# A graph network's edge sums with chunks that cross tile borders: 784 gathers a sum in place of 832

## The edit

The sorted records are laid out without a border at each tile: all tiles together fill 784 chunks, and a chunk may hold the end of one tile and the start of the next. A (chunk, tile) pair is a slot; there are 784 + 48 = 832 of them, and the products, routes and adds go by slots. A route's weight is set to 0 outside its tile. The tiles are ordered by size, the smallest first, so that it is known ahead how far the chunks can be behind the slots. Each slot's rank, tile, place in the ring and bounds are worked out on the chip. The gathered rows have one ring of 56 chunks in place of two buffers of 16; GpSimd waits once per two gathers.

```diff
-CHUNKS = (E + NT * (P - 1 + RUN - 1)) // P
+CHUNKS = -(-(E + NT * (RUN - 1)) // P)
+SLOTS = CHUNKS + NT - 1
-STEPS = CHUNKS // GB
+STEPS = SLOTS // GB
+RING = 56
...
+                s(dve.tensor_scalar(tile_size_wide[0:NT, :], psum[0:NT, 3, 64:64 + P], float(RUN - 1), None, ALU.add))
+                s(dve.scalar_tensor_tensor(size_order[0:NT, :], psum[0:NT, 3, 0:NT], 64.0, columns[0:NT, 0:NT], ALU.mult, ALU.add))
+                s(dve.scalar_tensor_tensor(own_order[0:NT, :], psum[0:NT, 3, 64:65], 64.0, part[0:NT, :], ALU.mult, ALU.add))
+                s(dve.tensor_scalar(smaller[0:NT, :], size_order[0:NT, :], own_order[0:NT, 0:1], 0.0, ALU.is_lt, ALU.add,
+                                    accum_out=rank[0:NT, :]))
+                dve.tensor_scalar(rank_hot[0:NT, :], columns[0:NT, 0:NT], rank[0:NT, 0:1], None, ALU.is_equal).then_inc(tiles_ordered, 1)
+                dve.wait_ge(tiles_ordered, RANKS_KNOWN)
+                dve.wait_ge(counts_made, RANKED_TILES)
...
+                def order_slots():
+
+                    s(dve.tensor_copy(end_i[:], end_of_rank[:, 0:NT]))
+                    s(dve.tensor_scalar(end_i[:], end_i[:], 7, None, ALU.logical_shift_right))
+                    s(dve.tensor_tensor(last_slot[:], end_i[:], columns[:, 0:NT], ALU.add))
+                    s(dve.tensor_copy(rank_tile_i[:], rank_tile_f[:]))
+                    s(dve.memset(rise[:], 0.0))
+                    s(dve.tensor_copy(rise[:, 0, :], size_of_rank[:, 0:NT]))
+                    for f, of in ((1, rank_tile_f), (2, size_of_rank)):
+                        s(dve.tensor_tensor(rise[:, f, 0:NT - 1], of[:, 1:NT], of[:, 0:NT - 1], ALU.subtract))
+                    wide = [P, SLOT_COLUMNS, NT]
+                    s(dve.tensor_tensor(passed, slot_no[:].unsqueeze(2).to_broadcast(wide), last_slot[:].unsqueeze(1).to_broadcast(wide), ALU.is_gt))
+                    s(dve.tensor_reduce(slot_rank[:], passed, AX.X, ALU.add))
+                    for f in range(3):
+                        s(dve.tensor_tensor(passed_of, passed, rise[:, f, :].unsqueeze(1).to_broadcast(wide), ALU.mult))
+                        s(dve.tensor_reduce(slot_values[:, f, :], passed_of, AX.X, ALU.add))
+                    s(dve.tensor_tensor(chunk_of_slot[:], slot_no[:], slot_rank[:], ALU.subtract))
...
+                    if g == MAP_AT:
+                        order_slots()
...
+            @block.gpsimd
+            def _(pool):
+                for b in range(7):
+                    pool.indirect_dma_start(
+                        slot_rows[:, b, :], None, by_chunk,
+                        bass.IndirectOffsetOnAxis(ap=slot_chunk[:, b:b + 1].bitcast(U32), axis=0)).then_inc(slot_rows_in[b // 4], 16)
...
+                    s(dve.scalar_tensor_tensor(weight[:, start:end], lo[:, start:end], part[:, 0:1], weight[:, start:end], ALU.is_le, ALU.mult))
+                    dve.scalar_tensor_tensor(weight[:, start:end], hi[:, start:end], part[:, 0:1], weight[:, start:end],
+                                             ALU.is_gt, ALU.mult).then_inc(weights_made, 1)
...
+                got = here("got", [P, RING, D])
...
+                def landed_by(first):
+
+                    return (GB * (first + GSEM - 1) + GB - 1) // (GB + 1) // GSEM
+
+                def first_slot_after(q):
+
+                    return next(first for first in range(0, SLOTS, GSEM) if landed_by(first) >= q)
...
                 @block.gpsimd
                 def _(pool):
-                    for n in range(STEPS):
-                        u = n % 2
-                        for g in range(GROUPS_OF):
-                            if n >= 2:
-                                pool.wait_ge(pairs_summed, ((n - 2) * GB + (g + 1) * GSEM) // 2)
+                    for q in range(CHUNKS // GSEM):
+                        for half in range(2):
+                            first = q * GSEM + half * (GSEM // 2)
+                            last_user = first + GSEM // 2 - 1 - RING + (NT - 1)
+                            done = last_user // 2 + 1 if first >= RING else 0
+                            if q >= 8:
+                                done = max(done, first_slot_after(q - 8) // 2 + 1)
+                            wait(pool, pairs_summed, done)
                             pool.sem_inc(dma_open, 1)
-                            for j in range(g * GSEM, (g + 1) * GSEM):
+                            for c in range(first, first + GSEM // 2):
                                 pool.indirect_dma_start(
-                                    got[:, u, j, :], None, rows,
...
+                                    got[:, c % RING, :], None, rows,
+                                    bass.IndirectOffsetOnAxis(ap=source[:, c:c + 1].bitcast(U32), axis=0)
+                                ).then_inc(gathered[q % 8], 16)
...
                             pe.wait_ge(routed, n * GROUPS_OF + g + 1)
-                            pe.wait_ge(gathered[u][g], (uses + n // 2 + 1) * (16 * GSEM))
+                            first = n * GB + g * GSEM
+                            for q in range(asked[0], landed_by(first) + 1):
+                                pe.wait_ge(gathered[q % 8], gathered_after(q))
+                            asked[0] = landed_by(first) + 1
+                            _, at = nc.values_load_multi_w_load_instructions(
+                                slot_ring[0:1, first:first + GSEM], engines=(mybir.EngineType.PE,), min_val=0, max_val=RING - 1,
+                                skip_runtime_bounds_check_because="the ring's places are below its size")
                             for j in range(g * GSEM, (g + 1) * GSEM):
                                 c = n * GB + j
                                 if c % 2 == 0 and c >= 2 * BANKS:
                                     pe.wait_ge(added, c - 2 * BANKS + 3)
-                                ins = pe.matmul(sums_of(c), route[:, u, j, :], got[:, u, j, :], start=True, stop=True)
+                                ins = pe.matmul(sums_of(c), route[:, u, j, :], row(got, at[j % GSEM]), start=True, stop=True)
```

More of the change, by code:

```diff
@@ L38 @@
 GSEM = 4
-STEPS = CHUNKS // GB
+STEPS = SLOTS // GB
+RING = 56
+SLOT_COLUMNS = -(-SLOTS // P)
 BANK = 512
@@ L225, in build @@
             base_hi, base_lo = (of[:].bitcast(BF16)[:, 0:EJ] for of in (src_i, dst_i))
-            nchunk_i = here("nchunk_i", [P, NT], I32)
-            nchunk, upto, first = here("nchunk", [P, NT]), here("upto", [P, NT]), here("first", [P, NT])
+            tile_size, size_of_rank, end_of_rank, first_of_rank = (here(w, [P, TP]) for w in ("tile_size", "size_of_rank", "end_of_rank", "first_of_rank"))
+            own_order, rank = here("own_order", [P, 1]), here("rank", [P, 1])
+            tile_first = here("tile_first", [P, 1])
+            end_i, last_slot = here("end_i", [P, NT], I32), here("last_slot", [P, NT])
+            rank_tile_f, rank_tile_i = here("rank_tile_f", [P, TP]), here("rank_tile_i", [P, TP], I32)
+            rise = here("rise", [P, 3, NT])
+            slot_values = here("slot_values", [P, 3, SLOT_COLUMNS])
+            slot_rank, chunk_of_slot, ring_no = (here(w, [P, SLOT_COLUMNS]) for w in ("slot_rank", "chunk_of_slot", "ring_no"))
+            slot_lo, slot_hi = here("slot_lo", [P, SLOT_COLUMNS]), here("slot_hi", [P, SLOT_COLUMNS])
+            slot_ints = here("slot_ints", [P, 3, SLOT_COLUMNS], I32)
             shift = here("shift", [P, NT + 1])
@@ L245, in build @@
             xn = here("xn", [P, 4, D])
+            tile_size_wide, tile_wide = xn[:, 0, 0:P], xn[:, 0, P:2 * P]
+            size_order, rank_hot, smaller, first_wide = (xn[:, 1, 64 * i:64 * i + NT] for i in range(4))
             minus_mean = here("minus_mean", [P, NT])
-            small_i = here("small_i", [P, 2 * P + NBLK * NG], I32)
+            small_i = value[:].rearrange("p u j f c -> p (u j f c)").bitcast(I32)[:, 0:2 * P + NBLK * NG]
             zero = to_row[:].rearrange("p u j q -> p (u j q)")
@@ L310, in _ @@
                     sp.dma_start(table[0][t * P:(t + 1) * P, :], xn[:, t % 4, :]).then_inc(stored[t % 4], 16)
+                    if t == MAP_AFTER:
+                        sp.wait_ge(map_ready, 1)
+                        by_slot = lambda of: of.rearrange("(k p) -> p k", p=P)
+                        for to, of in ((slot_rank_row, slot_ints[:, 0, :]), (slot_tile_row, slot_ints[:, 1, :]), (slot_ring_row, slot_ints[:, 2, :]),
+                                       (slot_lo_row, slot_lo[:]), (slot_hi_row, slot_hi[:])):
+                            sp.dma_start(by_slot(to), of, allow_slow_non_contiguous=True).then_inc(map_moved, 16)
+                        sp.dma_start(tile_of_rank_row.rearrange("(a r) -> a r", a=1), rank_tile_i[0:1, :]).then_inc(map_moved, 16)
                 for u in range(2):
@@ L356, in _ @@
                 s(dve.memset(ones[:], 1.0))
-                s(dve.tensor_scalar(ones_last[:], ones[:], part[:, 0:1], float(NLAST), ALU.mult, ALU.is_lt))
```

(122 more changed lines are left out.)

96 lines of the change are left out of this document (54 added, 42 removed).

## What the kernel has to compute

```python
def gnn0(x, row, col, A_values):            # first sum
    h = x @ W
    agg = segment_sum(A_values[:, None] * h[col], row, 6250)
    h = agg + bias
    # normalised over the nodes, gamma, beta, relu
def gnn1(x, row, col, edge_val):            # second sum
    aggr = segment_sum(edge_val[:, None] * x[col], row, 6250)
    aggr = aggr + (1.0 + eps) * x
    h = relu(relu(aggr @ W1 + b1) @ W2 + b2)
    # normalised over the features, scale, offset

edge_index = stack([src, dst])
x = x + gnn0(layernorm(x), ...)   # row = src (sum into), col = dst (gather from)
x = x + ffn0(layernorm(x))        # the better half of the nodes through a 256-1024-256 network
x = x + gnn1(layernorm(x), ...)
x = x + ffn1(layernorm(x))        # 8 experts 256-1024-256, the best 2 for each node
```

## Where the time went without the edit

| | before |
|---|---|
| time, median of 3 runs | 3754.25 us (3753.2 to 3756.02) |
| profiled execution, its time / its span | 3759.67 us / 3757.8 us |
| first gathers of the sums, in the profile | 387.9 us and 1878.1 us |
| TensorE (PE) busy | 2719.8 us, 72% |
| VectorE (DVE) busy | 2613.8 us, 70% |
| GpSimd (POOL) busy | 2289.3 us, 61% |
| ScalarE (ACT) busy | 1009.1 us, 27% |

### Profiler output for the unedited kernel

One profiled execution on the slowest core, in us unless ns is written; L12 is line 12 of the kernel. 1 busy time (PEld: TensorE's weight loads), 2 busy tenths in 40 slices (PEclk: granted clock), 3 DMA queues, 4 the chain that ended last, 5 costly groups with the idle time before them and its releaser, 6 DMA issues. The chain is left out here.

```text
span 3757.8 us, 52398 instructions
## 1 busy us (share of the span) xinstructions
PE 2719.8 (72%) x15261; PEld 2286.5 (61%) x15261; DVE 2613.8 (70%) x6410; ACT 1009.1 (27%) x2116; POOL 2289.3 (61%) x2235
## 2 busy tenths in 40 slices
PE   6887566656666664899856766776777469999996
PEld 4666344444444443889745555555555369999996
DVE  6997655555555554969677777777777568888884
ACT  0111000000000002545301111111111158888884
POOL 0555677777777774345377777777777115555553
PEclk9998777787777776999977888878877689999998
DMA  3010333333333334001133333333334527777776
GB/s 93 15 44 27 111 104 105 104 104 105 104 105 104 105 104 58 1 4 41 42 107 111 111 111 112 110 112 113 110 112 109 103 87 212 210 216 213 211 214 170
DMA packets 163822, 407.13 MB, mean 108 GB/s; under 512 B 41625, under 2 KB 91946, under 8 KB 150050
## 3 DMA queue, kind: packets, MB, share of 16 engines
q0 software_dynamic: 103680, 246.48, 25.5%
q1 hardware_dynamic: 59938, 158.27, 12.6%
HBM read 361.32 MB, written 49.52 MB: 109 GB/s over the span
## 5 line engine op out<-in xcount | busy, mean ns | idle before, releaser
L951 POOL DMA_INDIRECT g_got<-table,e_source x1664 | 1596.7, 960 | 551.7 <-issue 489.0
L1036 PE MATMUL psum<-g_got,g_route 128*128 128x256 f32 x3328 | 1140.0, 503 | 767.2 <-issue 492.1
L1036 PEld LDWEIGHTS psum<-g_got,g_route 128*128 128x128 f32 x3328 | 793.4, 250 | 1036.3 <-issue 646.8
L978 DVE TENSOR_TENSOR A<-A,psum 128x256 f32 x1664 | 699.9, 421 | 705.6 <-PE psum L1036 536.4
L961 DVE TENSOR_SCALAR g_route<-columns,e_local,e_weight 128x128 f32<-128x128 f32 x1664 | 472.0, 362 | 27.6 <-issue 11.4
L336 POOL DMA_INDIRECT records<-rec,place x120 | 154.9, 1291 | 209.4 <-ACT rec L503 120.6
L136 PE MATMUL psum<-e_xt_hi,e_w_hi 128*128 128x256 f32 x832 | 238.3, 286 | 36.0 <-DVE e_w_lo L1983 30.5
L1456 POOL TENSOR_TENSOR f_ht_lo<-f_ht,f_ht_hi 128x512 fp32r<-128x512 f32 x100 | 133.0, 1334 | 177.9 <-ACT f_ht_hi L1401 173.8
L1880 POOL DMA_INDIRECT combined<-e_y,e_homes x104 | 204.8, 1969 | 58.9 <-POOL e_homes L1876 43.1
L136 PE MATMUL psum<-e_w_hi,e_ht_hi 128*128 128x256 f32 x832 | 236.7, 284 | 3.3 <-DVE e_w_lo L1950 3.1
L138 PE MATMUL psum<-e_xt_hi,e_w_lo 128*128 128x256 f32 x832 | 232.9, 280 | 0.0
(11 more groups left out here) (373 smaller groups left out, 5113.8 us busy)
## 6 DMA issues: line engine op xcount, KB each, us to landing
e_w<-in_m_w SPq DMA_DIRECT2D x104, 1024.0 KB, 5.6
g_got<-table,e_source POOLq DMA_INDIRECT x1664, 2.7
expert_table<-g_normal SPq DMA_DIRECT2D x52, 128.0 KB, 1.9
combined<-X SPq DMA_DIRECT2D x1, 6400.0 KB, 20.3
table<-xn SPq DMA_DIRECT2D x49, 128.0 KB, 2.1
out<-combined SPq DMA_DIRECT2D x1, 6250.0 KB, 21.7
X<-in_x SPq DMA_DIRECT2D x1, 6144.0 KB
table<-f_ring SPq DMA_DIRECT2D x24, 256.0 KB, 2.1
```

The costliest lines, as they stand in the source:

```text
L951: pool.indirect_dma_start(got[:, u, j, :], None, rows, bass.IndirectOffsetOnAxis(ap=source[:, n * GB + j:n * GB + j + 1].bitcast(U32), axis=0)
L978: dve.tensor_tensor(to, to, sums_of(c), ALU.add).then_inc(added, 1)
L1036: ins = pe.matmul(sums_of(c), route[:, u, j, :], got[:, u, j, :], start=True, stop=True)
```

## A guess before measuring

GpSimd's gather issue was taken as the limit in both sums over the edges; 3,754 - 121 + 8 + 5 + 9 + 2 x 3 = 3,661 us. It predicted 3,662 us, 8 times in 10 between 3,640 and 3,700 us.

## Timing with the edit

Faster: a run takes 2.6% less time than it did.

The changed kernel takes 3655.69 us, the median of four runs (3652.63 to 3662.26), where the kernel before took 3754.82 us beside it (3753.2 to 3756.02): a ratio of 0.9739, 95% interval [0.9722, 0.9755], 99 us less. The profiled execution took 3662.26 us with a span of 3660.4 us (before: 3759.67 and 3757.8 us).

What follows compares the result with a forecast made beforehand.

Steps and rivals of the forecast that it cites:

- 121 us for this: In both edge sums: 832 gathers a sum become 784, so 2 x 48 x 1.26 = 121 us come off.
- That TensorE keeps up with 832 products in the time of 784 gathers: In both sums: one slot in 1.19 us fits TensorE, whose chunks take 0.94 us each at the low clock.
- the feared 1 us a group: In both sums: ring places read with TensorE idle, 1 us a group, add 47 us each, about 3,870 us; slower had 0.07.
- 3 us a sum for a short lead of the gathers in the ring: In both sums: a gather can start only some 8 slots after the product before it; waits cost 2 x 3 us.
- 8 us for the slot operations on VectorE: While records are made: 29 added operations, 8 wide at 0.45 us and 21 small at about 0.2, count in full.
- 5 us for the order of the tiles: In the preparation: ordering the tiles, with its two trips to TensorE, adds some 5 us.
- 9 us for reading slot records, masks and broadcasts: Before the first sum: gathered slot records, two masks and broadcasts add some 9 us.
- the preparation's sum, 22 us: Before the first sum: 8 us of VectorE operations, 5 us of tile order and 9 us of records, masks and broadcasts.
- The ends of the sums were taken as unchanged: After each sum's last gather: the prediction had no term for a change in this stretch.

## Review

### Why the prediction was right, and where its parts were not

The main cause of the 99 us is the number of gathers. GpSimd issues one after the other without a pause, in both kernels, each 1.262 us on average in the first sum and 1.266 us in the second, and each sum has 48 fewer: the time from its first to its last gather fell from 1049.1 to 988.3 us and from 1052.1 to 991.2 us, 121.7 us in all. With the old buffers and layout kept and 48 gathers a sum left out (so that part of the sums isn't computed), the same stretches took 989.4 and 990.3 us, and the kernel was 120.8 us ahead at the end of the second sum. The prediction had 121 us for this. The ends of the sums gave another 16 us, and the preparation took back 40 us.

- **That TensorE keeps up with 832 products in the time of 784 gathers** held. The four places in the ring of gathered rows that it reads for each group of four chunks show no cost: the group takes 1.89 us where the granted clock is 1.00 and 3.58 us where it is 0.53 (before 1.97 us at 1.00 and 3.75 us at 0.50), and the feared 1 us a group, which would have made it 3,870 us in all, did not come.
- **3 us a sum for a short lead of the gathers in the ring** was a cost that isn't there: the first gathers of the sums apart, one of the 1,568 starts 0.39 us after the one before it has ended, and all others within 0.31 us.
- **8 us for the slot operations on VectorE** was sized nearly right: the block takes 9.4 us, and as VectorE was busy 98.8 of 100 us there, all of it is on the path: the 28th of the 40 groups of scatters starts 10.0 us later.
- **5 us for the order of the tiles** was too much. Its two trips to TensorE delay the start of the main loop by 0.3 us (84.99 to 85.31) and the first scatter by 0.5 us. Before, VectorE and TensorE waited here anyway: TensorE stood 7.25 us for the transfer that moves the bases into place, and 3.26 us after.
- **9 us for reading slot records, masks and broadcasts** was 6.3 us.
- **The step that failed is the preparation's sum, 22 us, which measured 40 us: the prediction had no term for the writes of the slot map.** The map, which says for each slot its tile, its place in the ring and its bounds, goes to HBM in five transfers of 896 packets of 4 bytes. They hold the DMA engines (a share of 0.99 at 15 GB/s, averaged over 30 us), the scatters of the records wait 24 us behind them, and ScalarE, GpSimd and VectorE stand in turn. Written in rows of 512 bytes after one transpose on TensorE, the map let the last scatter start 18.1 us sooner, ScalarE's longest wait for a scatter at that point was 5.3 us in place of 24 us, and the kernel took 3642.2 us beside 3758.21 us for the kernel before, by the ratios about 19 us better than the change as made (6 us of uncertainty on either). The writes were in the diff (in its full text, marked as slow non-contiguous ones), and move only 3.5 KB each.
- **The ends of the sums were taken as unchanged, and shrank by 8.1 us each.** The old layout ends with 23 empty chunks, whose gathers read row 0 of the table 128 times each; these landed after 9.0 us in place of 2.7 us and TensorE finished late. With only their rows changed, they landed after 2.8 us, the ends shrank by 9.2 and 10.0 us, and the old kernel took 3738.5 us beside 3758.21 us. The changed layout has no empty chunks, and none of its gathers lands later than 3.8 us.

The two misses of size nearly cancel: 18 us more for the preparation, against 16 us at the ends of the sums and 6 us of waits that did not come. The total was met within 7 us (3,662 forecast, 3,655.7 measured), and that closeness is in part luck.

Part of the gain could be had in the old layout. The old kernel without the gathers of its 23 empty chunks a sum took 3719.05 us beside 3760.09 us, 41 us less; for that it must know how many chunks hold edges, 809 here. The other 25 of the 48 gathers a sum can go only where chunks cross tile borders.

Two things stay open. With the map written in rows the last scatter is still 15.7 us later than before the change; 9.4 us are the slot operations, and the other 6 us were not traced to one cause. About 3 of them stand at the 28th group of scatters (12.9 us later, where the change as made is 10.0 us later), and 3 come in the last ten groups, as they do in the change as made: there ScalarE waits for scatters 46.3 us between 300 and 370 us, where it waited 13.6 us before the change. And with the map's writes issued a second time the kernel took 3679.05 us beside 3758.21 us, 18 us more than the change as made by the ratios, with 6 us of uncertainty on either; the two profiled executions lie 13.9 us apart, of which 8.5 us stand in the record stage and 2.4 us between the first and the last gather of the first sum.

### What to carry to other kernels

Where one engine issues gathers back to back, as here one in 1.26 us, their number times their period is the time of the stage, and taking some out pays in full as long as the other engines' work is spread evenly beside them; work left behind the last gather comes back at the pace of the next slowest engine, here 0.6 us a chunk for VectorE's adds. Price a transfer by its packets and not by its bytes: here transposing writes of 4-byte elements, 3.5 KB each, held up the scatters and stores behind them for 24 us, and one transpose on TensorE ahead of them made rows of them. Padding isn't free either: if it can't be left out, let its indices point to different rows, which gave 20 us here.

### What the runs showed of the hardware

- Gathers of 128 rows of 1 KB land in 2.7 us when the rows differ, and in 9.0 us (median of 23 in a row) when all 128 indices name one row, with the DMA engines' share at 76% in place of 26% for nearly the same bytes (3.05 and 3.15 MB in 40 us).
- Five writes of 896 elements of 4 bytes from 128 partitions to HBM, issued within 3 us, occupied the engines for about 25 us; the scatters and 128 KB stores issued from 304 to 332 us landed after 24.3 and 23.6 us (median), against 2.3 and 2.1 us in the kernel before. The Trainium skill, DMA: Bandwidth & Descriptors, section Specifications, states that transfers under 512 B make the engine read, modify and write, and are below line rate; the write in rows of 512 bytes, after which the engines' share over the same 30 us was 0.14, agrees with that bound, though no run here tells the two mechanisms (element count and read-modify-write) apart.
- A ring place read into a register by TensorE's sequencer for each product, four at a time, showed no cost beside products that take 1.89 us (granted clock 1.00) to 3.58 us (0.53) for four chunks.
